# Blocks of ones multiplied by TensorE in the pauses of a transformer layer's opening

## The edit

In the opening, after each place's steps, TensorE issues a fixed number of matmuls of a block of bf16 ones with itself, 128 rows by 128 columns, into bank 0. No step of the opening uses this bank; the first chunk's first product starts it anew. The number depends on the step and in four entries on its quarter too. Steps without an entry get none, among them o_mix of quarters 2 and 3, u_turn0 of quarter 0, and x_turn0.

```diff
--- before.py
+++ after.py
@@ -1207,8 +1207,19 @@
                                        ident[:, :])
             ins.then_inc(wvT_ps, 1)
             pe.wait_ge(wvT_ok, 1)
+            pace = {"x_turn1": 8, "x_gram": 8, "m_turn": 6, "m_times_wqk": 5, "m_dots": 7, "m_rowdiag": 48, "m_times_wo": 5,
+                    "m_times_wv": 10, "u_route": 24}
+            pace_of = {("o_mix", 0): 0, ("o_mix", 1): 20, ("u_turn1", 0): 5, ("u_turn1", 1): 80}
+
+            def keep_clock(n):
+
+                for _ in range(n):
+                    t_.matmul(bank[0][:, 0:P], onesb[:, :], onesb[:, :], start=True, stop=True)
+
             for place in range(PLACES - LEAD):
                 attend(steps, place, 0)
+                for name, q in timetable[place]:
+                    keep_clock(pace_of.get((name, q), pace.get(name, 0)))
             for b in range(1, B):
                 cs = [shared_chunk(b - 1, j) for j in range(GB)] + [shared_chunk(b, 0)]
                 for j in range(GB):
```

## The computation

```python
def attn(x):                       # x: (4, 2048, 256), 16 heads of 16 channels
    qk, v = x @ Wqk, x @ Wv        # transposed and cut to (b, head, 16, n)
    dot = einsum('bhdn,bhen->bhde', qk, qk)
    logits = (2 * dot - q2[..., :, None] - q2[..., None, :]) / sqrt(n) * tau
    w = einsum('bhde,bhen->bhdn', softmax(logits), v)
    return w_as_tokens @ Wo
def ffn(x):                        # experts: 256 -> 1024 -> 256
    h = layernorm(x, ln_g, ln_b)
    # top 2 of 7 by h @ Wr, softmax gates, a capacity for each expert
    return routed + silu(h @ W1s) * (h @ W3s) @ W2s
x = x + layernorm(attn(layernorm(x)))
x = x + layernorm(ffn(layernorm(x)))
```

## The kernel as it stood

| what | before |
|---|---|
| median of 3 runs | 1194.78 us (1194.01 to 1196.54) |
| the profiled execution, its time and its span | 1200.61 us, 1198.9 us |
| TensorE busy | 1092.5 us, 91% |
| VectorE busy | 677.3 us, 56% |
| ScalarE busy | 514.5 us, 43% |
| GpSimd busy | 383.0 us, 32% |
| TensorE clock granted, mean over the span | 0.955 |

### Profiler output for the unedited kernel

How to read it: one execution, slowest core, us unless ns; L and a number is a source line. 1 busy time by engine, 2 the same in 40 slices (tenths; PEclk the granted TensorE clock), 3 DMA queues, 4 the chain that set the end, 5 groups by cost and what they waited for, 6 DMA issues and landing times. The chain is left out here.

```text
span 1198.9 us, 19328 instructions
## 1 busy us (share of the span) xinstructions
PE 1092.5 (91%) x6744; PEld 996.6 (83%) x6744; DVE 677.3 (56%) x1727; ACT 514.5 (43%) x911; POOL 383.0 (32%) x333
## 2 busy tenths in 40 slices
PE   3576999999999999999999996999999999999980
PEld 2365888888888888888888786999999999999870
DVE  5543783555783465683465642445464554645796
ACT  2323343344343334343334422546355454554564
POOL 3411444011453011453011465243443533312233
PEclk9666999999999999999999997999999999999995
DMA  4684333015333024223015425144252532336596
GB/s 149 214 332 160 106 98 120 14 53 176 106 102 128 1 68 162 107 102 128 1 63 184 143 96 184 37 121 104 60 137 42 123 98 60 78 85 192 161 347 235
DMA packets 85483, 146.13 MB, mean 122 GB/s; under 512 B 10516, under 2 KB 61848, under 8 KB 85408
## 3 DMA queue, kind: packets, MB, share of 16 engines
q1 hardware_dynamic: 69072, 117.69, 29.5%
q0 software_dynamic: 16336, 27.48, 9.2%
HBM read 76.34 MB, written 68.78 MB: 121 GB/s over the span
## 5 line engine op out<-in xcount | busy, mean ns | idle before, releaser
L1497 DVE TENSOR_TENSOR sb_act<-bank,sb_act 128x512 f32<-128x512 f32 (+2 forms) x240 | 148.7, 620 | 405.0 <-PE bank L1015 334.5
L1013 PE MATMUL bank<-sb_h_hi,sb_wup_lo 128*128 128x512 f32 (+2 forms) x960 | 354.9, 370 | 15.7 <-DVE sb_h_lo L1467 12.7
L1015 PE MATMUL bank<-sb_h_hi,sb_wup_hi 128*128 128x512 f32 (+2 forms) x960 | 352.3, 367 | 0.0
L1014 PE MATMUL bank<-sb_h_lo,sb_wup_hi 128*128 128x512 f32 (+2 forms) x960 | 351.8, 366 | 0.0
L935 ACT ACTIVATE sb_act<-bank 128x512 f32<-128x512 f32 (+2 forms) x240 | 129.8, 541 | 438.0 <-PE bank L1015 339.3
L1013 PE MATMUL bank<-sb_wdn_hi,sb_act_lo 128*128 128x256 f32 (+1 forms) x848 | 249.4, 294 | 12.4 <-DVE sb_act_lo L1473 12.0
L1015 PE MATMUL bank<-sb_wdn_hi,sb_act_hi 128*128 128x256 f32 (+1 forms) x848 | 239.3, 282 | 0.0
L1014 PE MATMUL bank<-sb_wdn_lo,sb_act_hi 128*128 128x256 f32 (+1 forms) x848 | 238.9, 282 | 0.0
L1013 PEld LDWEIGHTS bank<-sb_h_hi,sb_wup_lo 128*128 128x128 f32 x960 | 182.2, 190 | 34.3 <-DVE sb_h_lo L1467 13.4
L1015 PEld LDWEIGHTS bank<-sb_h_hi,sb_wup_hi 128*128 128x128 f32 x960 | 182.2, 190 | 22.9
L1014 PEld LDWEIGHTS bank<-sb_h_lo,sb_wup_hi 128*128 128x128 f32 x960 | 182.8, 190 | 17.8
(11 more groups left out here) (180 smaller groups left out, 1341.2 us busy)
## 6 DMA issues: line engine op xcount, KB each, us to landing
sb_xin<-in_L_ffn_W_dram SPq DMA_DIRECT2D x28, 512.0 KB
sent_scratch<-sb_act SPq DMA_DIRECT2D x8, 1548.0 KB, 21.1
sb_xin<-in_L_attn_x_dram SPq DMA_DIRECT2D x16, 512.0 KB
sb_x<-in_L_attn_x_dram SPq DMA_DIRECT2D x16, 512.0 KB
x_scratch<-sb_x SPq DMA_DIRECT2D x16, 512.0 KB, 3.7
hT_scratch<-sb_hr SPq DMA_DIRECT2D x16, 512.0 KB
sb_hfull<-hT_scratch SPq DMA_DIRECT2D x16, 512.0 KB
y_scratch<-sb_ysb SPq DMA_DIRECT2D x14, 512.0 KB, 3.4
```

What stands on the lines that cost most here:

```text
L1013: t_.matmul(o, a_lo, b_hi, start=start, stop=False, skip_group_check=True)
L1014: t_.matmul(o, a_hi, b_lo, start=False, stop=False, skip_group_check=True)
L1015: return t_.matmul(o, a_hi, b_hi, start=False, stop=stop, skip_group_check=True)
L1497: v.tensor_tensor(act[:, m % 2, 0:c.w], bank[(4 if c.wide and m % 2 else 0) + 1][:, 0:c.w], act[:, m % 2, 0:c.w], ALU.mult).then_inc(act_o ...
```

## Measured

New time over old: 0.9977, so close to no change.

| what | before | after |
|---|---|---|
| median of 12 runs each | 1194.80 us (1192.46 to 1198.05) | 1192.51 us (1190.81 to 1194.38) |
| ratio | 1 | 0.9977, 95% interval 0.9967 to 0.9987 |
| profiled execution, its span | 1200.61, 1198.9 us | 1192.85, 1191.1 us |
| TensorE clock granted, mean | 0.955 | 0.969 |

The change makes the kernel faster by 2.3 us. The two traces differ by more, 7.8 us, since the traced execution of before lay above all twelve timed runs; so the traces are compared landmark by landmark here and not by their spans. The landmarks are those of one execution each, and that of before was a slow one, so their differences need not be those of the medians.

A forecast was written before the change was run, and what follows sets the result against it. TensorE, busy for 91% of the span, was taken to set the pace from the first feed-forward chunk on. Gains of 2.5 + 1 + 1 + 1, about 5.5 us, gave 1189.3 us from 1194.8, range 1184 to 1194.5.

The forecast's parts named there:

- what is saved before the last transposes: Opening up to the last pause: 2.5 us for the chain, 1 for dots and first o_mix, 1 for the last o_mix.
- The pause of 10.09 us: Last pause before the first feed-forward chunk: 80 dummies fill 4.8 us of it at full clock or 8.6 at half.
- the opening's lead passes on whole: From the first feed-forward chunk on TensorE sets the pace, so gains before 108.84 us reach the end nearly whole.
- the last pause and the slow start: Before and in the first chunk: clock 0.50 from 104 to 114 us may stay; 1 us counted as won.
- the chain with the first o_mix: Opening's small products: 2 to 3 us won in the chain, 1 us for the dots and first o_mix.
- the last o_mix: Late in the opening: could save 2.4 us, its dummies may take 2.6 against a shorter pause; 1 us counted.
- 80 dummies do not keep the clock for the first chunk: Last pause: 80 dummies do not fill its 10.09 us, so the first chunk's slow start may stay.
- the estimate of 0.11 us for one: Time of one 128-column dummy at 1.2 GHz, estimated from the last o_mix's products; 0.06 us at 2.4 GHz.
- the long pause of the chain: Pause of 5.36 us before Wo and Wv: 48 dummies fill only 2.9 us, so the clock may fall again.
- the 24 dummies ahead of the last o_mix: Just before the last o_mix: may take 2.6 us if the clock is still low, against a shorter pause.
- the half clock that was counted as recoverable: Opening: half of real work done at half clock can be won; Wqk, Wo and Wv 4.5 us less at full clock.

## Afterwards

### Why the prediction was wrong

- **Outcome.** The forecast was 1189.3 us, range 1184 to 1194.5, a gain of 5.5 us. Measured: 1192.51 us, a gain of 2.3 (ratio 0.9977, 0.9967 to 0.9987). The direction is right and the time lies inside the range; the size is less than half of the forecast.
- **Main cause of the measured outcome.** The dummies keep TensorE at full clock (1.00 or 0.87 instead of 0.50) in stretches where its products are links of a serial chain, so in the two traces the opening's last transposes begin at 92.40 us instead of 97.71, 5.3 us earlier. But the first chunk needs h read back from memory, and that read, issued 5.3 us earlier, lasts 8.2 us instead of 5.7: the chunk starts only 2.8 us earlier. That this read bounds the opening's end is shown: with it issued one place earlier the first chunk of the changed kernel starts at 100.54 us instead of 106.06, and the kernel takes 1185.43 us instead of 1192.51. The same edit without dummies gives 1189.85 us. The measured gain is 3.2 us short of the forecast, and how they split is not shown: a part is the longer read, a part is that the trace of before had a lower clock than most executions of that kernel (below).
- **Failed step: what is saved before the last transposes was added up as if it reached the first chunk, with 1 us more won in the last pause.** The pause of 10.09 us was read as room for dummies and not as the time of a transfer that has neighbours. The load of x ahead of the read had been issued at 93.28 us, 7.5 us before the read. With the dummies it stayed at 93.21 us: the store that frees its buffer was issued earlier (86.70 us instead of 88.53) but landed no sooner. The read moved to 2.3 us behind the load, and the pause grew from 10.1 to 12.8 us. Beyond the first chunk the forecast's step, that the opening's lead passes on whole, held: the lead of 3.6 us at the router's first count was 3.6 to 3.7 at each of the next four as well.
- **The mis-sized term.** For the last pause and the slow start the sum had 1 us won. The traces show 2.5 lost in the pause and 0.8 won in the first chunk, together 1.7 lost. The terms before it came out near or above the forecast in the same two traces: 3.5 us for the chain with the first o_mix, and 3.5 measured at its start; 1 us for the last o_mix, and 1.8 more by the last transposes. Against a trace without dummies that had a better clock, they came to less (see the clock of before, below).
- **Right: 80 dummies do not keep the clock for the first chunk.** They took 4.63 us at full clock, 58 ns each (0.06 had been estimated; at half clock the estimate of 0.11 us for one gives 8.8 us for 80, not the 8.6 of the forecast). 8.15 us of idle time followed, and the clock was 0.50 again. With 190 of them it stayed at 1.00, and the median was 1189.36 us.
- **Right: 48 dummies at full clock do not fill the long pause of the chain.** They took 2.84 us and 3.21 us of idle time remained. The product by Wo behind it then took 1.13 us in one trace and 2.06 to 2.08, as at half clock, in three others of kernels with the same dummies.
- **Near: the 24 dummies ahead of the last o_mix pay back little more than they cost.** The forecast counted 1 us won. Two traces show nothing won: with only the dummies in the chain of small products the last o_mix started 1.4 us earlier and took 4.7 us instead of 3.3, and the last transposes stood at 92.41 us against 92.40.
- **What the forecast could not know: the trace of before had an unlucky clock.** The product by Wqk took 3.14 us there, most of it at half clock. It took 1.99 us in a kernel without any dummies whose opening is the same but for the earlier read of h, and the last transposes of that kernel began at 95.62 us instead of 97.71. Measured against that one, the changed kernel's last transposes (92.40 us) are 3.2 us earlier and not 5.3. The timed runs say the same: of 28 runs of the kernel before, the four with a mean granted clock of 0.955, that of its trace, took 1198.84 to 1199.38 us, and the three with 0.963 took 1191.08 to 1192.17 us. A part of the half clock that was counted as recoverable is thus not there in every execution. In the Trainium skill, "TensorE: Matmul & The Clock Gate", section "Part 1: The HAM clock gate", the monitor that sets the clock runs free of the kernel, so the point where the clock changes differs between runs of one kernel. The traces here agree: 3.14 and 1.99 us for the same product in the same code.
- **Open.** Which block of dummies earns the gain: with only the 81 in the chain of small products the median was 1193.80 us (ratio 0.9992, 0.9974 to 1.0009), with all but those 1192.36 us (0.9977, 0.9963 to 0.9990), and they do not add up. How much of the longer read is due to the load of x: the read took 8.2 and 7.9 us where that load was in flight at its issue, and 5.7, 6.3 and 7.2 us where it had landed; with the load moved behind the read it took 6.3 us. And whether the dummies are worth more once the read is early: 4.4 us by the medians against 2.3, but in the traces 2.2 at the router's first count against 3.6.

### What to carry to other kernels

Filling an engine's pauses to hold its clock paid here in a serial chain, and only up to the next bound: before counting a lead as won, look at which transfer the next stage waits for and what stands beside it when it is issued earlier. Moving that one read by one place won more (7.1 us with dummies, 5.5 us without) than 274 dummies (2.3 us). The read could move because its own data had already been stored, and SyncE did not wait for them; it only stood behind another store in the order of issue. Where the clock depends on the phase of an execution, take the price of a low clock from more than one trace.

### What the runs showed of the hardware

- The granted clock can stay at 0.50 while TensorE is counted as fully busy: over 84 to 88 us of the changed kernel it was busy for 4.00 of 4.00 us at 0.50, and the 16 products of 7 columns took 3.58 us. They took 1.84 us at 1.00 in the first chunk of the run with 190 dummies.
- The granted clock in identical code differs between executions by enough to matter: 1.99 or 3.14 us for the product by Wqk without dummies before it, 1.13 or 2.07 us for that by Wo behind 48 dummies.
- The dummies go with a somewhat smaller spread: 12 timed runs of the kernel before range from 1192.46 to 1198.05 us, 12 of the changed kernel from 1190.81 to 1194.38 us. Ten runs with all dummies and the load of x moved range over 4.8 us, so this is weak.
- One read of 512 KB took between 4.7 and 8.2 us. Issued directly behind one load it took 4.7 us in the kernel with dummies and 6.4 us in that without.
